# Chunked cross-attention: k, q and the output in 7 transfers a unit instead of 14, output tiles in weight space, five mask tiles

## The edit

The dense tiles of k and q hold both halves, and one transfer copies both: k in 4 transfers a unit (8 before), one step after the first half could have gone; q in 2 (4 before). The output of a unit is one tile and one store (2 before). The output tiles all lie in w_rows and w_t, which are free after the weights are split, and out_sb0 is gone. There are five mask tiles in place of four, and the load of a mask waits for the product four units back.

```diff
-        mask = [sb(f"mask{i}", [P, UNIT], F32) for i in range(4)]
+        mask = [sb(f"mask{i}", [P, UNIT], F32) for i in range(MASKS)]
-        q_dense = [sb(f"q_dense{g}", [P, 2, UNIT // 2, 2], F16) for g in range(G)]
+        q_dense = sb("q_dense", [P, G, 2, UNIT // 2, 2], F16)
-        k_dense = [sb(f"k_dense{g}", [P, 2, UNIT], F16) for g in range(G)]
+        k_dense = sb("k_dense", [P, G, 2, UNIT], F16)
...
-        out_tiles = [sb("out_sb0", [P, UNIT], F32)[:, :]]
-        out_tiles += [w_t[:, 4 * m:4 * m + 4, :].rearrange("p a c -> p (a c)") for m in range(1, 4)]
-        out_tiles += [w_rows[:, 2 * i:2 * i + 2, :].rearrange("p a c -> p (a c)") for i in range(UB * G // 2)]
+        out_tiles = [w_rows[:, 4 * i:4 * i + 4, :].rearrange("p (g a) c -> p g (a c)", g=G) for i in range(UB // 2)]
+        out_tiles += [w_t[:, 8 * i:8 * i + 8, :].rearrange("p (g a) c -> p g (a c)", g=G) for i in range(UB // 2)]
...
                 j = qk_of(at, 1)
-                if j is not None and j % 4 < G:
-                    spread = v, g = j // 4, j % 4
+                if j is not None and j % 4 == 1:
+                    spread_k = v = j // 4
...
-                    waits += [(k_lo_done, UB * G, v * G + g + 1, 1), (scored, SB, (v - 1) * SU, 1)]
+                    waits += [(k_lo_done, UB * G, (v + 1) * G, 1), (scored, SB, (v - 1) * SU, 1)]
-                if j is not None and j % 4 >= G:
-                    spread_q = v, g = j // 4, j % 2
+                if j is not None and j % 4 == 3:
+                    spread_q = v = j // 4
...
-                    waits.append((y_masked, UB * G, (v_mask - 3) * G, 1))
+                    waits.append((y_masked, UB * G, (v_mask - MASKS + 1) * G, 1))
...
-                        sp.dma_start(k_sb[v % 2][rows, g, :, quad % 2, :], k_dense[g][rows, :, :]) \
+                        sp.dma_start(k_sb[v % 2][rows, :, :, quad % 2, :].rearrange("p g s t -> p (g s) t"),
+                                     k_dense[rows, :, :, :].rearrange("p g s t -> p (g s) t")) \
                           .then_inc(k_spread[v % 2], 16)
...
-                        dst = q_sb[v % 2][rows, g, :, :, CHUNK * up:CHUNK * up + CHUNK, :]
-                        sp.dma_start(dst.rearrange("p s n t c -> p (s n) (t c)"),
-                                     q_dense[g][rows, :, :, :].rearrange("p s (n t) c -> p (s n) (t c)", t=CHUNK)) \
+                        dst = q_sb[v % 2][rows, :, :, :, CHUNK * up:CHUNK * up + CHUNK, :]
+                        src = q_dense[rows, :, :, :, :].rearrange("p g s (n t) c -> p (g s n) (t c)", t=CHUNK)
+                        sp.dma_start(dst.rearrange("p g s n t c -> p (g s n) (t c)"), src) \
                           .then_inc(q_spread[v % 2], 16)
...
-                    for g in range(G):
-                        m = v * G + g
-
-                        wait(sp, at, out_done, UB * G, n * UB * G + m + 1)
-                        sp.dma_start(out_v[at.b + n, g, :, tokens(v)], out_tiles[m]).then_inc(stored[m], 16)
+
+                    wait(sp, at, out_done, UB * G, n * UB * G + (v + 1) * G)
+                    sp.dma_start(out_v[at.b + n, :, :, tokens(v)].rearrange("g p t -> p g t"), out_tiles[v]) \
+                      .then_inc(stored[v], 16)
```

More of the change, by code:

```diff
@@ L49 @@
 SU = UNIT // STEP
+MASKS = 5
 CU = UNIT // CHUNK
@@ L197, in build @@
         x_loaded = [sem(f"x_loaded{i}") for i in range(2)]
-        mask_loaded = [sem(f"mask_loaded{i}") for i in range(4)]
+        mask_loaded = [sem(f"mask_loaded{i}") for i in range(MASKS)]
         k_spread = [sem(f"k_spread{i}") for i in range(2)]
@@ L201, in build @@
         q_spread = [sem(f"q_spread{i}") for i in range(2)]
-        stored = [sem(f"stored{i}") for i in range(UB * G)]
+        stored = [sem(f"stored{i}") for i in range(UB)]
         ctx_hi_done, ctx_lo_done, masked_done = sem("ctx_hi_done"), sem("ctx_lo_done"), sem("masked_done")
@@ L327, in step @@
             def step(at):
-                spread, waits = None, []
+                spread_k, spread_q, waits = None, None, []
                 j = qk_of(at, 1)
-                if j is not None and j % 4 < G:
-                    spread = v, g = j // 4, j % 4
-                    if at.fixed and at.b == 0 and v < 2 and g == 0:
+                if j is not None and j % 4 == 1:
+                    spread_k = v = j // 4
+                    if v < 2:
                         sp.wait_ge(k_zeroed, v + 1)
-                    waits += [(k_lo_done, UB * G, v * G + g + 1, 1), (scored, SB, (v - 1) * SU, 1)]
-                spread_q = None
-                if j is not None and j % 4 >= G:
-                    spread_q = v, g = j // 4, j % 2
-                    if v < 2 and g == 0:
+                    waits += [(k_lo_done, UB * G, (v + 1) * G, 1), (scored, SB, (v - 1) * SU, 1)]
+                if j is not None and j % 4 == 3:
+                    spread_q = v = j // 4
+                    if v < 2:
                         sp.wait_ge(q_zeroed, v + 1)
-                    waits += [(q_lo_done, UB * G, v * G + g + 1, 1), (scored, SB, (v - 1) * SU, 1)]
+                    waits += [(q_lo_done, UB * G, (v + 1) * G, 1), (scored, SB, (v - 1) * SU, 1)]
                 v_ctx, v_mask, v_x = ctx_load_of(at), mask_load_of(at), x_load_of(at)
@@ L353, in step @@
                 wait_all(sp, at, waits, registers)
-                if spread is not None:
-                    v, g = spread
+                if spread_k is not None:
+                    v = spread_k
                     for quad in range(4):
                         rows = slice(DH * quad, DH * (quad + 1))
-                        sp.dma_start(k_sb[v % 2][rows, g, :, quad % 2, :], k_dense[g][rows, :, :]) \
+                        sp.dma_start(k_sb[v % 2][rows, :, :, quad % 2, :].rearrange("p g s t -> p (g s) t"),
+                                     k_dense[rows, :, :, :].rearrange("p g s t -> p (g s) t")) \
                           .then_inc(k_spread[v % 2], 16)
                 if spread_q is not None:
-                    v, g = spread_q
+                    v = spread_q
                     for up in range(2):
                         rows = slice(64 * up, 64 * up + 64)
-                        dst = q_sb[v % 2][rows, g, :, :, CHUNK * up:CHUNK * up + CHUNK, :]
-                        sp.dma_start(dst.rearrange("p s n t c -> p (s n) (t c)"),
-                                     q_dense[g][rows, :, :, :].rearrange("p s (n t) c -> p (s n) (t c)", t=CHUNK)) \
+                        dst = q_sb[v % 2][rows, :, :, :, CHUNK * up:CHUNK * up + CHUNK, :]
+                        src = q_dense[rows, :, :, :, :].rearrange("p g s (n t) c -> p (g s n) (t c)", t=CHUNK)
+                        sp.dma_start(dst.rearrange("p g s n t c -> p (g s n) (t c)"), src) \
                           .then_inc(q_spread[v % 2], 16)
@@ L372, in step @@
                     row = masks[at.b + v // UB, :, tokens(v)]
-                    sp.dma_start(mask[v % 4][:, :], row.to_broadcast([P, UNIT])).then_inc(mask_loaded[v % 4], 16)
+                    sp.dma_start(mask[v % MASKS][:, :], row.to_broadcast([P, UNIT])) \
+                      .then_inc(mask_loaded[v % MASKS], 16)
                 if v_x is not None:
@@ L423, in step @@
                     wait(pool, at, qk_hi_done, SB, j + 1)
-                    pool.tensor_tensor(k_dense[g][:, LO, :], k_whole[g][:, :], k_dense[g][:, HI, :], ALU.subtract) \
+                    pool.tensor_tensor(k_dense[:, g, LO, :], k_whole[g][:, :], k_dense[:, g, HI, :], ALU.subtract) \
                         .then_inc(k_lo_done, 1)
@@ L523, in step @@
                     wait(act, at, rstd_done, 3, 3 * n + 3)
+                    wait(act, at, stored[v], 1, n + 1, 16)
                     for g in range(G):
-                        m = v * G + g
-                        wait(act, at, stored[m], 1, n + 1, 16)
-                        nc.scalar.activation(out_tiles[m], z_sb[:, v, g, :], ACT.Identity,
+                        nc.scalar.activation(out_tiles[v][:, g, :], z_sb[:, v, g, :], ACT.Identity,
                                              bias=shift[:, g:g + 1], scale=rstd[:, g:g + 1]).then_inc(out_done, 1)
@@ L553, in step @@
                         nc.scalar.activation(k_whole[g][:, :], qk_bank[:, :], ACT.Identity, bias=bias)
-                        wait(act, at, k_spread[(v - 1) % 2], UB // 2, (v + 1) // 2, 16 * 4 * G)
-                        nc.scalar.activation(k_dense[g][:, HI, :], qk_bank[:, :], ACT.Identity, bias=bias) \
+                        wait(act, at, k_spread[(v - 1) % 2], UB // 2, (v + 1) // 2, 16 * 4)
+                        nc.scalar.activation(k_dense[:, g, HI, :], qk_bank[:, :], ACT.Identity, bias=bias) \
                             .then_inc(qk_hi_done, 1)
                     else:
-                        wait(act, at, q_spread[(v - 1) % 2], UB // 2, (v + 1) // 2, 16 * 2 * G)
-                        nc.scalar.activation(q_dense[g][:, HI, :, :], q_bank(), ACT.Identity,
```

(18 more changed lines are left out.)

## The computation

```python
def _chunk_attn(q, k, v, masks, W_in, b_in, W_out, b_out):   # q = k = v = ctx
    def proj(t, W, b):
        t = t.transpose(0, 2, 1) @ W.T + b
        return t.reshape(N, nc, CHUNK, H, Dh)
    qh, kh, vh = proj(q, Wq, bq), proj(k, Wk, bk), proj(v, Wv, bv)
    scores = jnp.einsum('bnqhd,bnkhd->bnhqk', qh, kh) * scale
    scores = scores + jnp.where(km[:, :, None, None, :] > 0, 0.0, NEG)
    attn = jax.nn.softmax(scores, axis=-1)
    out = jnp.einsum('bnhqk,bnkhd->bnqhd', attn, vh).reshape(N, T, C)
    out = out @ W_out.T + b_out
    return out.transpose(0, 2, 1) * masks

out = _chunk_attn(ctx, ctx, ctx, masks, W_in, b_in, W_out, b_out) + x
mu, var = mean and variance of out over the tokens
return (out - mu) * rsqrt(var + 1e-5)
```

## Where the time went without the edit

| what | before |
|---|---|
| time, median of 3 runs (lowest to highest) | 1364.06 us (1361.98 to 1368.64) |
| the profiled execution: its time / its span | 1364.58 / 1362.7 us |
| TensorE matmul busy | 1281.3 us (94%) |
| VectorE busy | 1040.8 us (76%) |
| GpSimd busy | 926.7 us (68%) |
| ScalarE busy | 873.9 us (64%) |
| mean busy share of the 16 DMA engines, queue q1 | 67.4% |
| mean granted TensorE clock | 0.987 |
| chain that ended last | TensorE 55%, SyncE queue (SPq) 27%, DMA 6% |

### Profiler output for the unedited kernel

One profiled execution on the slowest core, in us unless ns is written; L12 is line 12 of the kernel. 1 busy time (PEld: TensorE's weight loads), 2 busy tenths in 40 slices (PEclk: granted clock), 3 DMA queues, 4 the chain that ended last, 5 costly groups with the idle time before them and its releaser, 6 DMA issues.

```text
span 1362.7 us, 37547 instructions
## 1 busy us (share of the span) xinstructions
PE 1281.3 (94%) x14360; PEld 1085.3 (80%) x14360; DVE 1040.8 (76%) x1901; ACT 873.9 (64%) x1488; POOL 926.7 (68%) x843
## 2 busy tenths in 40 slices
PE   5899999999999998999999999999999999999994
PEld 4788878888887887888888787887878878887883
DVE  5687877878777877887867787787778778787793
ACT  3565665757666675666757567576666757657563
POOL 3476767767676776766757677676776767677664
PEclk9999999999999999999999999999999999999998
DMA  4666677676767667677666767767676776767663
GB/s 116 136 154 153 131 199 162 173 171 148 190 151 188 149 160 197 135 199 161 157 171 151 193 147 173 167 150 186 159 194 142 167 187 139 205 149 177 157 159 105
DMA packets 511251, 221.67 MB, mean 163 GB/s; under 512 B 419936, under 2 KB 453728, under 8 KB 511072
## 3 DMA queue, kind: packets, MB, share of 16 engines
q1 hardware_dynamic: 511072, 219.26, 67.4%
HBM read 84.94 MB, written 33.55 MB: 87 GB/s over the span
## 4 chain that ended last, share of the span: by engine, by line
PE 55%; SPq 27%; DMA 6%; POOL 4%; issue 3%; DVE 2%; ACT 1%; ACTq 0%; DVEq 0%; POOLq 0%
PE qk_bank L706 16%; PE vy_bank L706 9%; SPq L391 9%; SPq L358 8%; PE o_bank L794 8%; PE s_bank L731 8%; PE vy_bank L773 7%; PE t_bank L742 5%; DMA q_sb<-q_dense 5%; SPq L365 4%; SPq L399 3%; PE s_bank L722 3%; POOL k_dense L424 2%; POOL z_sb L468 2%; DMA v_sb<-v_dense 1%
## 5 line engine op out<-in xcount | busy, mean ns | idle before, releaser
L432 POOL TENSOR_TENSOR probs<-probs,row_inv 128x512 f32<-128x512 f32 x256 | 270.4, 1056 | 93.2 <-DVE row_inv L647 92.9
L544 ACT ACTIVATE probs<-probs 128x512 f32<-128x512 f32 x256 | 163.3, 638 | 153.3 <-DVE probs L634 153.2
L458 POOL TENSOR_TENSOR ctx_lo<-ctx_raw,ctx_hi 128x512 fp32r<-128x512 f32 x128 | 162.7, 1294 | 143.7 <-ACT ctx_hi L484 143.7
L468 POOL TENSOR_TENSOR z_sb<-y_sb,x_sb 128x512 f32<-128x512 f32 x128 | 165.2, 1291 | 125.4 <-DVE y_sb L625 124.7
L794 PEld LDWEIGHTS o_bank<-pt_hi,v_sb 128*128 128x128 f16 x4096 | 186.7, 98 | 46.0 <-issue 34.3
L731 PEld LDWEIGHTS s_bank<-k_sb,q_sb 128*128 128x128 f16 x3072 | 197.0, 99 | 31.1 <-issue 1.6
L794 PE MATMUL o_bank<-pt_hi,v_sb 128*128 128x64 f16 x4096 | 216.7, 194 | 4.7 <-DVE pt_lo L640 4.7
L731 PE MATMUL s_bank<-k_sb,q_sb 128*128 128x128 f16 x3072 | 217.3, 221 | 0.0
L794 PE MATMUL o_bank<-pt_lo,v_sb 128*128 128x64 f16 x2048 | 206.4, 193 | 0.0
L625 DVE SCALAR_TENSOR_TENSOR y_sb<-vy_bank,y_bias,mask 128x512 f32<-128x512 f32 x128 | 96.0, 750 | 138.0 <-PE vy_bank L706 137.7
L706 PE MATMUL qk_bank<-ctx_hi,w_hi 128*128 128x512 f32 x512 | 184.9, 442 | 6.9 <-ACT k_dense L556 4.1
(11 more groups left out here) (68 smaller groups left out, 2587.3 us busy)
## 6 DMA issues: line engine op xcount, KB each, us to landing
ctx_raw<-in_ctx_dram SPq DMA_DIRECT2D x64, 512.0 KB, 4.9
k_sb<-k_dense SPq DMA_DIRECT2D x512, 64.0 KB, 2.1
q_sb<-q_dense SPq DMA_DIRECT2D x256, 128.0 KB, 2.8
v_sb<-v_dense SPq DMA_DIRECT2D x512, 64.0 KB, 3.7
x_sb<-in_x_dram SPq DMA_DIRECT2D x64, 512.0 KB, 5.8
mask<-in_mask_Bx1x_ff_dram SPq DMA_DIRECT2D x64, 256.0 KB, 4.1
out_dram<-w_rows SPq DMA_DIRECT2D x64, 256.0 KB, 3.3
out_dram<-w_t SPq DMA_DIRECT2D x48, 256.0 KB, 2.8
```

Of the source, the lines that this page charges most:

```text
L432: pool.tensor_tensor(p3, p3, inv, ALU.mult).then_inc(normed, 1)
L468: pool.tensor_tensor(z_sb[:, v % UB, g, :], y_sb[:, :], x_sb[v % 2][:, g, :], ALU.add) \
```

## Timing with the edit

The kernel now needs 4.5% less time.

The changed kernel takes 1305.01 us (median of 4 runs, 1302.8 to 1307.02) against 1363.94 us (1361.98 to 1368.64, 4 runs) before: ratio 0.9546, 95% interval 0.9511 to 0.958. The forecast was 1326 us with a range of 1314 to 1350, so the direction was right and the gain was underrated: 58.9 us came off, and the range ended 9 us too high.

The account below looks back on a forecast made before the run. The prediction took the kernel to be bound by TensorE, now and then by the one queue issuing every transfer. 1364 less 44 us of q waits is 1320; about 6 us of waits staying gives 1326 us, range 1314 to 1350.

Parts of the forecast that it names:

- the issues were the limit, and not the transfer engines: At TensorE's waits for q (44.0 us in 27): the one queue was still issuing other transfers, about 0.65 us each.
- 7 issues less save 4.6 us of queue time a unit: On the issuing queue: 7 of about 25 issues a unit go (four k, two q, one output), 4.6 of some 21 us.
- q would be issued 3 to 5 us earlier: Last q transfers of a unit: fewer q, k and output issues ahead, so they leave the queue 3 to 5 us earlier.
- the doubled q pair would land an estimated 1 to 2 us later: Last q pair of a unit: twice the bytes cost 1 to 2 us more landing, leaving a net gain of 2 to 4.
- The way to the other side: Transfer engines set the q waits: pair lands 3 us later, 30 more units wait 1 us, 1390 us; slower by over 0.5%: 0.05.
- all seven saved issues count alike: On the queue, each unit: every issue removed, of k, q or output, was counted at the same about 0.65 us.
- the fifth mask tile frees the queue: At the mask load: the queue no longer waits for the same step's product with the mask; no size given.
- a few waits, about 6 us, should stay: Where loads, stores and spreads meet: some TensorE waits remain or become waits for other engines, about 6 us.
- the sum took a wait's price to be its length: TensorE's q waits over the whole kernel: removing them was counted as 44 us off 1364, giving 1320 us.

## Afterwards

### Why the prediction was right in direction and too small

**The main cause.** TensorE waited for q because the one queue that issues transfers was behind with its issues. Joining k alone (four transfers a unit in place of eight, behind the wait for the second half) brought 1365.38 us down to 1302.56, the whole gain and more; the finished change has 1305.01. Issuing the changed kernel's 7 joined transfers as 14 at the same places, with the same bytes and behind the same waits of the queue, brought back 48 of the 59 us. With k's eight transfers all moved to the later place the kernel took 1338.72 us: 36 us more than with four there, and 29 us less than before. How those 29 us divide between the first half's wait and the place of its issues is open; with k joined, keeping that wait cost some 4 us or nothing (1306.82 against 1302.56, with overlapping intervals).

**That the issues were the limit, and not the transfer engines: right in the main.** The last pair of q transfers left the queue 6.5 us after q was ready in the mean before, 0.2 us after it now. The transfer engines are busier (73.5% against 67.4%) in the shorter time. One issue took 0.64 us in the median, 2.1 to 5.8 us went by until a transfer landed, and 25 issues stood one behind the other in a unit of some 21 us, so the last q pair waited for all those ahead of it: the issues filled 1147.3 of the 1362.7 us. The Trainium skill says in "DMA: Bandwidth & Descriptors", section "Issuing engines are not separate DMA queues", that the sequencer's time to initiate a transfer is usually small relative to the transfer itself. For a single transfer the trace agrees (0.64 us against 2.1 to 5.8); the sum over one queue is another matter, as the 1147.3 us show.

**That 7 issues less save 4.6 us of queue time a unit, at about 0.65 us each: too much.** It was 2.6 us (1147.3 to 978.0 us over 64 units), since more issues took over 1 us than before (286 against 156). In the very rows that the prediction read, four k issues took 3.27 us, which is 0.82 each and not 0.65. Over the whole trace q's own issues took 92 us less, but those of context and x 94 us more; whether the one follows from the other was not tested.

**That q would be issued 3 to 5 us earlier: right in kind, too little in size.** Measured from the moment when q is ready, the last pair left 6.2 us earlier in the mean (6.45 to 0.23 us). Part of that is order and not number, as the 29 us above show.

**That the doubled q pair would land an estimated 1 to 2 us later: right, and worth more than it seemed.** It landed in 4.7 us in place of 2.8. With q joined alone the kernel took 1378.82 us, 13 us more than the one before, so this part of the change is a loss wherever the queue is still late; with k joined there is slack for it. The way to the other side that the prediction named, a landing 3 us or more later and no earlier issue, did not come about (its own figures, 30 waits of 1 us on top of 1364, give 1394 and not 1390 us).

**That all seven saved issues count alike: wrong in detail.** The output joined alone brought 17 us (1348.15 against 1365.38), k 63, q lost 13. They don't add up, since after k alone no wait for q is left to remove.

**That the fifth mask tile frees the queue: not needed for the gain.** Before the change the queue was late, and the trace shows no wait of it for the product with the mask. With k joined alone and four mask tiles it did wait for it, 74.0 us, and the kernel took 1302.56 us all the same; with five tiles, in the finished change, 6.4 us of such waits are left. The fifth tile was not run by itself.

**That a few waits, about 6 us, should stay: wrong.** None stayed; the joined k by itself gave the queue enough slack at every end of a batch.

**The step that failed: the sum took a wait's price to be its length.** It subtracted 44 us of waits and left TensorE's busy time as it was. The busy time fell by 14.5 us, since in seven places of the kernel before the granted clock fell to 1.2 GHz at the end of a wait and some microseconds of matmuls ran at half speed. The clock's missing share before, summed over windows, is 13.7 us (12.7 of them while TensorE was busy). The sum with this term, and without the 6 us of waits that were to stay, is 1364 less 44 less 14, 1306 us; 1305.01 was measured. The experiments agree in sign each time: with q joined alone the waits were 9.1 us longer and the busy time 11.1 us longer, with the output joined alone 13.0 and 6.3 us shorter. The Trainium skill describes this in "TensorE: Matmul & The Clock Gate", section "HAM oscillation — how this bites in real kernels": a wait for a transfer lets the clock fall to half, and the work behind it starts cold. The trace agrees, with falls at the end of waits of 1.85 to 3.21 us; it also has waits of 2.45, 2.72 and 2.93 us without one, so the length alone doesn't say which wait is followed by a fall.

### What to carry to other kernels

Where TensorE waits for a transfer, compare the moment at which its data was ready with the moment of its issue: a gap filled without a pause with other issues of the same queue points to the count of transfers as the limit. Here joining the ones ahead of it (k) helped, while joining the late one itself (q) made it land later and the kernel slower. Join first what has slack (here k, whose second half is ready 8.4 us before q's) and leave alone what is awaited (here q). After joining, sum up the queue's issue times again, as they may have grown. When waits of 2 to 3 us go away, look at the granted clock around them and add what it lost to the gain.

### What the runs showed of the hardware

- In the median an issue costs the queue about the same whatever its size: before, 0.59 us for 512 KB of context, 0.64 us for 128 KB of q and 0.62 us for 64 KB of k. But it is not a constant: 156 of 1606 issues took over 1 us before, 286 of 1158 after, where the context's median rose to 1.47 us, mostly behind the doubled q pair. What stretches them was not tested.
- In the kernel before, TensorE's clock fell from 2.4 to 1.2 GHz at the end of seven waits, 1.85 to 3.21 us long; this cost about 14 us on top of the waits' own length.
- Twice the bytes in a copy within the on-chip memory land 1.24 times as late for k (2.6 against 2.1 us) and 1.68 times for q (4.7 against 2.8 us); q has the shorter runs of contiguous bytes (256 against 1024), but the two were not separated from what else the transfer engines did.
